# Graph kernel on one core: in layers two and three, 16 edge tiles of feature columns copied by ScalarE and turned by TensorE, in place of 8 tiles of row DMAs; SyncE's layer-one slots moved

### What does this kernel compute?

```python
N, E, D, R, L = 6250, 106250, 128, 8, 3
def _rgcn_layer(x, src, dst, edge_type, W, W_root, b):
    out = x @ W_root + b
    x_src = x[src]
    for r in range(R):
        mask = (edge_type == r)
        agg = segment_sum(x_src * mask[:, None], dst)
        cnt = segment_sum(mask, dst)
        out = out + (agg / maximum(cnt, 1)[:, None]) @ W[r]
    return out
h = x
for i in range(L):
    h = _rgcn_layer(h, src, dst, edge_type, Ws[i], W_roots[i], bs[i])
    if i < L - 1: h = relu(h)
out = layernorm(x + h)
```

### Which lines change?

In layers two and three ScalarE's 8 tiles of row DMAs go. In their place it takes 16 tiles, at blocks 19, 31, 43 and so on to 199. It loads eight node numbers and copies eight feature columns of `h_t` (128 partitions x 1 element) to `act_cols`, 16 such steps in 12 blocks, so that each third block has two. TensorE transposes `act_cols` into a bank of `ps_w` two blocks after the last step (`TURN`), and ScalarE copies that bank to the ring slot four blocks after it (`LAND`), four blocks ahead of use (`USE` is 8). GpSimd has 802 tiles in each of these layers. Since `h_t` is now read in layer three, `x_again` gets memory of its own, on buffers that only layer one uses. In layer one ScalarE keeps its 8 tiles of row DMAs and SyncE's 14 tiles move to blocks 14, 24, 28, 43, 58, 74, 89, 105, 120, 136, 151, 167, 182 and 198.

```diff
+COLUMNS = {"act": (GT - 2, (0, 12))}
+TURN, LAND, USE = 2, 4, 8
+def column_tiles(who, kind):
+    t, (steps,) = COLUMNS[who][0], COLUMNS[who][1][kind:kind + 1]
+    found = []
+    while steps:
+        first = len(found) * steps
+        at = [first + k * steps * LOADS // P for k in range(P // LOADS)]
+        if at[-1] + USE >= NQ - 1:
+            break
+        found.append(((at[-1] + USE) * GT + t, at))
+    return found
 def owners(kind):
-    sync = {q * GT + GT - 1: "sync" for q in spread(20, NQ - 6, SYNC_TILES)}
-    act = {q * GT + GT - 2: "act" for q in range(G, NQ - 8, SPACE)}
-    return {**sync, **act}
+    at = spread(20, NQ - 6, SYNC_TILES) if kind else [14, 24] + spread(G + 2, NQ - 10, SYNC_TILES - 2)
+    owned = {q * GT + GT - 1: "sync" for q in at}
+    if kind == 0:
+        owned.update({q * GT + GT - 2: "act_rows" for q in range(G, NQ - 8, SPACE)})
+    for who in COLUMNS:
+        owned.update({tile: who for tile, _ in column_tiles(who, kind)})
+    return owned
...
-        x_again = h_t[:, 0:NS * P].rearrange("p (t d) -> p t d", d=D)
+        x_again = sb("x_again", [P, NS, D], F32)
...
-            take(sp, h_free)
...
+            def copy_columns(n, e):
+                b = n % 2
+                if e == 0:
+                    act.wait_ge(act_idx_in[b], act.snap(idx_of[b]))
+                    act.sem_inc(act_step, 1)
+                    take(act, act_step)
+                node = load_value(act, act_row_idx[0:1, b, e:e + LOADS], 0, N - 1,
+                                  "the graph's edges join its nodes")
+                for j in range(LOADS):
+                    ins = nc.scalar.copy(act_cols[:, b, e + j:e + j + 1], h_t[:, bass.ds(node[j], 1)])
+                if e + LOADS == P:
+                    ins.then_inc(act_cols_ready, 1)
+            def land_columns(n, tile):
+                take(act, act_cols_turned)
+                nc.scalar.copy(ring[:, tile // GT % G, tile % GT, :], turned_cols("act", n)).then_inc(act_cols_in, 1)
...
+                        for n, (tile, at) in enumerate(mine):
+                            for k in range(P // LOADS):
+                                if at[k] == q:
+                                    copy_columns(n, k * LOADS)
+                            if at[-1] == q and n + 2 < len(mine):
+                                row_numbers(mine[n + 2][0], n % 2)
+                            if at[-1] + LAND == q:
+                                land_columns(n, tile)
...
+            def turn_columns(who, n):
+                take(pe, cols_ready[who])
+                nc.tensor.transpose(turned_cols(who, n), cols[who][:, n % 2, :], ident[:, :])\
+                  .then_inc(cols_turned[who], 1)
...
+                    elif who:
+                        take(pe, cols_in[who])
...
+                            for n, (_, at) in enumerate(column_tiles(who, kind)):
+                                if at[-1] + TURN == q:
+                                    turn_columns(who, n)
```

More of the change, by code:

```diff
@@ L133, in rgcn @@
         act_row_idx = sb("act_row_idx", [1, 2, P], I32)
+        act_cols = sb("act_cols", [D, 2, P], F32)
         ring = sb("ring", [P, G, GT, D], F32)
@@ L137, in rgcn, with sb_first @@
         oh_cell_t = sb("oh_cell_t", [CELLS, 2, GT * P], BF16)
-        count_cell = sb("count_cell", [P, UNITS, CELLS, CT], BF16)
-        count_bkt = sb("count_bkt", [P, UNITS, BWIN, CT], BF16)
         oh_bkt = sb("oh_bkt", [P, G * GT, NEAR], BF16)
-        picked = sb("picked", [P, G * GT, NEAR, PARTS], F32)
         looked = sb("looked", [P, G * GT], F32)
         sums = sb("sums", [D, 2, R, PAIR, WIN], F32)
-        inverse = sb("inverse", [CELLS, BPAD], F32)
-        inv_rest = sb("inv_rest", [CELLS, BPAD], F32)
-        inv_parts = sb("inv_parts", [CELLS, BPAD, PARTS], BF16)
+        with ExitStack() as first:
+            def sb_first(name, shape, dt):
+                return first.enter_context(nc.sbuf_tensor(name, shape, dt))
+            count_cell = sb_first("count_cell", [P, UNITS, CELLS, CT], BF16)
+            count_bkt = sb_first("count_bkt", [P, UNITS, BWIN, CT], BF16)
+            picked = sb_first("picked", [P, G * GT, NEAR, PARTS], F32)
+            inverse = sb_first("inverse", [CELLS, BPAD], F32)
+            inv_rest = sb_first("inv_rest", [CELLS, BPAD], F32)
+            inv_parts = sb_first("inv_parts", [CELLS, BPAD, PARTS], BF16)
+        x_again = sb("x_again", [P, NS, D], F32)
+        spare = 2 * (UNITS * (CELLS + BWIN) * CT + BPAD * PARTS) + 4 * (G * GT * NEAR * PARTS + 2 * BPAD - NS * D)
+        sb("x_again_rest", [P, -(-spare // 4) + 16], F32)
         with ExitStack() as early:
@@ L239, in rgcn @@
         act_rows_in = pair("act_rows_in")
+        act_cols_ready = sem("act_cols_ready")
+        act_cols_turned = sem("act_cols_turned")
+        act_cols_in = sem("act_cols_in")
         table_ready_act = sem("table_ready_act")
@@ L255, in rgcn @@
         r_free = pair("r_free")
-        h_free = sem("h_free")
         stats_in = sem("stats_in")
@@ L296, in rgcn, with turned_cols @@
         banks = ps_r + ps_a + ps_o
+        def turned_cols(who, n):
+            return {"act": ps_w, "dve": ps_r}[who][n % 2][:, 0:P]
         block = ctx.enter_context(nc.Block())
@@ L904, in evacuate, with layer_sums @@
                   .then_inc(a_free if q % 2 == 0 else sums_full[b], 1)
-            def layer_sums(source, kind):
+            def layer_sums(kind):
                 look = kind == 0
[L908 to L914, removed]
+                tiles = [i for i in range(NT) if OWNERS[kind].get(i) == "act_rows"]
+                mine = column_tiles("act", kind)
                 with act.Fori(0, count_of):
                     act.sem_inc(root_added, 1)
-                    for b, tile in enumerate(tiles[0:2]):
+                    for b, tile in enumerate((tiles + [tile for tile, _ in mine])[0:2]):
                         row_numbers(tile, b)
@@ L927, in layer_sums @@
                             turned(q - 1 + AHEAD, ps_r[(q - 1 + AHEAD) % 2])
[L928 to L936, removed]
+                        for n, tile in enumerate(tiles):
+                            for k in range(P // LOADS):
+                                if tile // GT - G + 1 + k * 3 // 2 == q:
+                                    gather_rows(x, n, tile, k * LOADS)
+                                    if k + 1 == P // LOADS and n + 2 < len(tiles):
+                                        row_numbers(tiles[n + 2], n % 2)
+                        for n, (tile, at) in enumerate(mine):
+                            for k in range(P // LOADS):
+                                if at[k] == q:
[4 more added lines that the diff above has]
+                                land_columns(n, tile)
+                    if tiles:
+                        rows_now = [act.snap(reg) for reg in rows_of]
+                        for b in range(2):
+                            act.wait_ge(act_rows_in[b], rows_now[b])
                     act.sem_inc(sync_pass_open, 1)
@@ L942, in _ @@
                     take(act, table_ready_act)
-                layer_sums(table if layer else x, min(layer, 1))
+                layer_sums(min(layer, 1))
                 for n in range(0, NB, 2):
@@ L959, in _ @@
                 clear_pad()
-            act.sem_inc(h_free, 1)
             take(act, table_ready_act)
-            layer_sums(table, 1)
+            layer_sums(1)
             for n in range(NB + 1):
@@ L1127, in _ @@
                 pe.reg_mov(reg, 0)
-            rows_of = {who: [pe.alloc_register(f"{who}_rows_needed{b}") for b in range(2)]
-                       for who in ("sync", "act")}
+            rows_of = {who: [pe.alloc_register(f"{who}_needed{b}") for b in range(2)]
+                       for who in ("sync", "act_rows")}
             for regs in rows_of.values():
@@ L1132, in _ @@
                     pe.reg_mov(reg, 0)
-            rows_in = {"sync": sync_rows_in, "act": act_rows_in}
+            rows_in = {"sync": sync_rows_in, "act_rows": act_rows_in}
+            cols_ready = {"act": act_cols_ready}
+            cols_turned = {"act": act_cols_turned}
+            cols_in = {"act": act_cols_in}
+            cols = {"act": act_cols}
+            def turn_columns(who, n):
+                take(pe, cols_ready[who])
+                nc.tensor.transpose(turned_cols(who, n), cols[who][:, n % 2, :], ident[:, :])\
+                  .then_inc(cols_turned[who], 1)
             def sum_edges(q, kind):
```

2 lines of the change are left out of this document (1 added, 1 removed).

### What did one profiled run look like?

How to read it: one execution, slowest core, us unless ns; L and a number is a source line. 1 busy time by engine, 2 the same in 40 slices (tenths; PEclk the granted TensorE clock), 3 DMA queues, 4 the chain that set the end, 5 groups by cost and what they waited for, 6 DMA issues and landing times. The chain is left out here.

```text
span 3241.0 us, 78756 instructions
## 1 busy us (share of the span) xinstructions
PE 2111.5 (65%) x13004; PEld 1936.7 (60%) x13004; DVE 1251.7 (39%) x5754; ACT 553.7 (17%) x983; POOL 2309.5 (71%) x2445
## 2 busy tenths in 40 slices
PE   7977777777667566566666556556656556656656
PEld 6866666666556445555556556555555555556556
DVE  5544444444434433333333333333333333333334
ACT  1122222222222221111111111112111111111113
POOL 6657777777777177777777777747777777777773
PEclk9978888888878877777767776768777877777777
DMA  3112222222222122222222222232222222222232
GB/s 103 46 37 56 56 56 56 56 56 56 55 56 56 53 61 56 55 55 56 56 56 55 56 56 55 56 82 55 56 55 55 56 56 56 56 55 56 55 94 63
DMA packets 124472, 187.87 MB, mean 58 GB/s; under 512 B 48603, under 2 KB 82026, under 8 KB 123978
## 3 DMA queue, kind: packets, MB, share of 16 engines
q0 software_dynamic: 77760, 159.41, 18.8%
q1 hardware_dynamic: 40026, 21.85, 2.4%
q10 hardware_dynamic: 6192, 1.60, 0.2%
HBM read 173.06 MB, written 9.60 MB: 56 GB/s over the span
## 5 line engine op out<-in xcount | busy, mean ns | idle before, releaser
L439 POOL DMA_INDIRECT ring<-node_table,src_t x1620 | 1532.8, 946 | 586.6 <-issue 433.3
L1153 PE MATMUL ps_a<-onehot,ring 128*128 128x128 f32 x4992 | 897.0, 335 | 980.0 <-DMA ring<-node_table,src_t 755.9
L649 DVE TENSOR_SCALAR onehot<-iota,key,weight 128x128 f32<-128x128 f32 x2496 | 885.9, 368 | 1424.7 <-DVEq L266 1415.2
L1153 PEld LDWEIGHTS ps_a<-onehot,ring 128*128 128x128 f32 x4992 | 771.0, 236 | 1055.9 <-DMA ring<-node_table,src_t 710.9
L439 POOL DMA_INDIRECT ring<-in_x,src_t x810 | 774.3, 956 | 296.2 <-issue 190.1
L1163 PE MATMUL ps_o<-sums,w_rel 128*128 128x128 f32 x4992 | 937.7, 367 | 62.4 <-PEq L266 62.3
L1163 PEld LDWEIGHTS ps_o<-sums,w_rel 128*128 128x128 f32 x4992 | 917.8, 284 | 71.8 <-issue 71.8
L902 ACT COPY sums<-ps_a 128x512 f32<-128x512 f32 x624 | 364.8, 585 | 2331.4 <-ACTq L266 2174.5
L660 DVE TENSOR_TENSOR out_t<-out_t,ps_o 128x16 f32 x2496 | 437.4, 175 | 51.2 <-DVEq L266 36.4
L531 DVE TENSOR_TENSOR oh_cell<-cell_t,iota_bf 128x256 bf16<-128x256 bf16 x208 | 61.2, 295 | 407.7 <-DVEq L266 372.6
L888 ACT CAST oh_cell_t<-ps_r 64x512 bf16<-64x512 f32 x202 | 116.9, 579 | 139.9 <-ACTq L266 139.5
(11 more groups left out here) (140 smaller groups left out, 418.0 us busy)
## 6 DMA issues: line engine op xcount, KB each, us to landing
ring<-node_table SPq DMA_DIRECT2D x3584, 0.5 KB
ring<-node_table ACTq DMA_DIRECT2D x2048, 0.5 KB
ring<-in_x SPq DMA_DIRECT2D x1792, 0.5 KB
ring<-node_table,src_t POOLq DMA_INDIRECT x1620
ring<-in_x ACTq DMA_DIRECT2D x1024, 0.5 KB
ring<-in_x,src_t POOLq DMA_INDIRECT x810
node_table<-ring SPq DMA_DIRECT2D x24, 256.0 KB
out_rows<-ring SPq DMA_DIRECT2D x12, 256.0 KB
```

The source lines that it names most:

```text
L439: nc.gpsimd.indirect_dma_start(out=ring[:, q % G, t, :], out_offset=None, in_=source, in_offset=bass.IndirectOffsetOnAxis(ap=src_t[:, q * ...
L649: ins = nc.vector.tensor_scalar(onehot[:, b, t, :], iota_1[:, :], key[:, col:col + 1], weight[:, col:col + 1], ALU.is_equal, ALU.mult)
L1153: ins = nc.tensor.matmul(ps_a[b][:, t * KEYS:(t + 1) * KEYS], ring[:, q % G, t, :], onehot[:, b, t, :], start=True, stop=True)
```

### What were the times without the change?

| | us |
|---|---|
| median of 3 runs | 3231.51 |
| lowest, highest | 3230.74, 3236.58 |
| the profiled execution's own time | 3242.82 |
| its span | 3241.0 |

### What was predicted before the run?

GpSimd's gather issue was taken to bound layers two and three, SyncE's late tiles the end of layer one. -34.5 - 20.0 = -54.5 us, from median 3231.5 to 3177; own range 3172 to 3184, outer bounds 3170 to 3203.

### Faster or slower?

Run time went down by 1.2%.

| | before | changed |
|---|---|---|
| median of 4 runs | 3231.12 | 3191.91 |
| lowest, highest | 3230.24, 3236.58 | 3189.28, 3193.84 |
| own time of the profiled execution | 3242.82 | 3189.28 |

The ratio of the runs is 0.9875, with a 95% interval from 0.9858 to 0.9892: 39 us faster, where 54.5 had been forecast. The profiled execution came out at 3189.3, where the prediction's sum gives 3242.8 - 54.5 = 3188.3. Its median, 3191.9, lies between the outer bounds of the prediction (3170 and 3203), but outside the forecast's own range (3172 to 3184).

What follows compares the result with a forecast made beforehand.

Steps and rivals of the forecast that it cites:

- SyncE's slots: Layer one: moved tiles stop SyncE holding up TensorE, GpSimd sets the end, next pass starts at 1103.1 not 1137.64; gain 34.5 us.
- the restart: Start of layer two: predicted at 1103.1 instead of 1137.64, 23.4 us after layer one's last evacuation at 1079.7.
- the lag: End of layer one: last evacuation predicted 4.9 us behind the end of GpSimd's last gather, with 3 to 9 us allowed.
- the step that found SyncE's late rows and its idle start: Layer one: TensorE waits 66.6 us for SyncE's tiles; SyncE's idle 125 us at the start are lacking at the end.
- GpSimd's gathers: Layers two and three: 802 gathers instead of 810 at 1.251 us, 10.0 us gained in each; together 20.0 us.
- ScalarE's copies: Layers two and three: copies 0.20 us, steps 2.5, 51.2 us per twelve blocks against GpSimd's 57.7; hidden, price 0.
- Rival A: Layers two and three: copies wait for each other, 0.37 us each, ScalarE becomes the bound; loses 483 us, about 3660; 7%.
- B: Layer one gives less as other waits grow: 3195 if a quarter of 66.6 us returns, 3211 if nothing; 11%.
- C: Saved gathers don't shorten layers two and three, through delayed evacuations or SyncE's vanished lead: 3197; 6%.
- the same difference gives 3177: Whole kernel: the 54.5 us gain summed against the profiled 3242.8 was taken off the runs' median 3231.5, giving 3177.

Runs made afterwards that it cites:

- 5 blocks: The changed kernel with a tile of columns each 5 blocks instead of 12, 779 gathers a layer: 3165.6 us in one run.
- eight and six blocks: The changed kernel with a tile of columns each 8 or each 6 blocks instead of 12, 794 and 785 gathers a layer: medians 3164.8 and 3144.9 us.

### Why was the prediction right, and where it was off?

- **SyncE's slots, 34.5 us.** Alone they gave 32.5 (3238.9 to 3206.4) and 29.3 by the medians on another chip (ratio 0.9903). In the change's trace the restart is at 1104.2 (1103.1 predicted), the lag 4.1 us (4.9) and the waits for single rows 29.8 us (27). GpSimd's last gather ends 2.6 us later than predicted (1077.4 and 1074.8), and the shorter lag and restart (22.7 us for 23.4) make up for part of that. The bound moved from SyncE to GpSimd, as written; the step that found SyncE's late rows and its idle start holds.
- **GpSimd's gathers, 20.0 us.** Alone 19.6. In the change's own trace layer two gives 9.6 us, and layer three 8.2 from its first to its last gather, as the gathers stand 1.254 us apart; behind the last gather the span is 2.2 us shorter (46.8 for 49.0), which nothing in the prediction says. So that the profiled execution met the sum within 1 us is partly luck. Five versions of the count, from 810 to 785 gathers, follow 1.251 us each.
- **ScalarE's copies, price 0.** Right, with the size of the term off: a copy costs 0.093 us and not 0.20, a step 1.6 and not 2.5. Twelve blocks take ScalarE some 16 x 1.6 + 11.2 = 37 us instead of 51. The prediction put 0.15 us on the register instruction in front of each copy; it takes 37 ns, and took that in front of the row DMAs before. The Trainium skill (ScalarE: Activation LUTs, section What ACT_TABLE_LOAD costs) gives 186 ns plus 0.833 ns an element for an ACTIVATE with immediate scale and bias, and an overlap of about 93 ns back to back. The trace agrees for these copies: 187 ns each, starts 93 ns apart, with the address from a register. That figure would have been the better choice than my nearest row.
- **Rival A, ScalarE as the bound.** Not at 12 blocks. That ScalarE can become the bound was shown at 5 blocks, and that it is not yet at 6. Its price was far too high where it was tried: 3360 had been expected for five blocks and 3166 was measured, in one run, since the steps of a late ScalarE stand 1.31 us apart and not 1.60. The 3660 of the prediction was for copies of 0.37 us, which never occurred, so no run shows it.
- **Rivals B and C.** Neither occurred: with the slots alone the border is full, with the columns alone so is the gain of the gathers. Yet it was their part of the range, up to 3203, into which the median fell. That the range held is luck: neither of the reasons for which it reached that far came true.
- **The sum against the median.** This is the step that failed, "the same difference gives 3177". The sum was made against an execution of 3242.8, of which 11.7 us were not in the runs' median. I took all of the difference off the forecast, as if it lay in a part that both kernels share. The changed kernel didn't show it: its medians are 3191.9 and 3186.4, near the 3188.3 that the sum gives from 3242.8. From eight and six blocks, with the missing gathers added back at 1.251 us, it would be at an estimated 3185 and 3187 on the two other chips. The medians of before are 3225.9, 3231.1, 3237.6 and 3238.9, so the gain is 39 us where before is at 3226 or 3231, and by the parts 52 where it is at 3239.
- **Why before varies stays open.** In four traces the start of layer two follows one credit, over a range of 3.7 us, and the credit goes with the granted clock. That doesn't cover the 13 us between the medians. Kernels with moved slots, which don't hang on that credit, vary as much at the same place (3.2 us). Behind the start of layer two the traces with 810 gathers in each layer differ by 5.5 us more (2097.9 to 2103.4 us to the end of the span, the profiled execution of before being the longest). The mean granted clock of a whole execution doesn't sort the times either: on the chip where before is quick, 3237.3 had 0.776 and 3224.6 had 0.772. An execution of before near 3226 was not traced.

### What carries over to other kernels?

Look for the engine whose own issue rate never pauses inside a stage, and count its instructions: here the time followed GpSimd's 1.251 us a gather through five versions, and any engine with idle time may take some of its work, until that one's waits in front of its other duties are nearly used up (175 us of them are left in layer two with six blocks and 51 with five, and five is slower than six). When a stage's end hangs on a late helper, look at the helper's first idle time, since work moved there shortens the end, until another engine sets it: here the last evacuation came 33 us earlier, and GpSimd was the next bound. And make a sum against an execution with the caution that what sets that execution apart from the median need not be there in the new kernel. Give both numbers, the sum from the traced execution and the old median less the gain, and hold neither for sure before the new kernel is timed.

### What did the runs show that was not expected?

- Copies of one column, with an address from a register each, start 0.093 us apart on ScalarE, half of their own 0.187 us.
- Between two steps ScalarE stands idle for 0.76 us when it is ahead of its work and mostly for 0.47 when it is late, though the load of the eight numbers takes 0.55 us in both.
- The kernel of before differs by 13 us between chips or executions in its median, the changed one by 5. In four traces of the layer-one schedule of before, 3 us of the differences go with one credit at the start of the stage; the rest is not explained.
